# Seven layer norms of an eight-core two-layer transformer kernel: two-step normalisation of the first half, and one bank and one engine for each transposed half

## The edit

Three things change in all seven norms. First, VectorE subtracts the mean from the first half in an instruction of its own, ahead of its wait for the root, and multiplies by the reciprocal afterwards; the second half keeps its single instruction. Second, each transposed half now has a bank of its own and raises `ln_turned` by itself, and VectorE evicts the first half and ScalarE the second at every norm. Third, the first consumer of `xT` waits for half 0 ahead of its first matmul and for half 1 only ahead of its second. At norms C, E and F the copy of the residual stream to `X` now stands behind VectorE's eviction of the first half (C and F had none; at E it stood ahead of it).

```diff
+        LN_BANKS = {LN_A: (7, 6), LN_B: (0, 3), LN_M: (0, 3), LN_C: (0, 3), LN_D: (0, 2), LN_E: (0, 7), LN_F: (0, 7)}
...
# ScalarE
-                def ln_keep(i, bank):
-                    act.wait_ge(s("ln_turned"), i + 1)
-                    A(xT[:, :, :], ps[bank][:, 0:KT * T].rearrange("p (k i) -> p k i", k=KT), ACT.Copy).then_inc(s("ln_kept"), 1)
+                def ln_second_half(i, bank, which=None):
+
+                    act.wait_ge(s("ln_turned"), KT * i + 2)
+                    if which is None:
+                        A(xT[:, 1, :], ps[bank][:, 0:T], ACT.Copy).then_inc(s("ln_half1"), 1)
+                    else:
+                        A(xT[:, 1, :], ps[bank][:, 0:T], ACT.Identity, scale=gb(which, 0, 1), bias=gb(which, 1, 1)).then_inc(s("ln_half1"), 1)
...
# VectorE
                 def ln_norm(i, src):
 
+                    dve.wait_ge(s("ln_var"), i + 1)
+                    c.link(V.tensor_scalar(xn[:, tile(0)], src[:, tile(0)], mv[:, 0:1], None, ALU.subtract))
                     dve.wait_ge(s("ln_std"), i + 1)
                     c.link(V.reciprocal(std[:, 1:2], std[:, 1:2]))
-                    for k in range(KT):
-                        V.tensor_scalar(xn[:, tile(k)], src[:, tile(k)], mv[:, 0:1], std[:, 1:2], ALU.subtract, ALU.mult).then_inc(s("ln_norm"), 1)
-
-                def ln_affine(i, which, bank):
-
-                    dve.wait_ge(s("ln_turned"), i + 1)
-                    V.tensor_scalar(xT[:, 0, :], ps[bank][:, 0:T], gb(which, 0, 0), gb(which, 1, 0), ALU.mult, ALU.add).then_inc(s("ln_affine"), 1)
+                    V.tensor_scalar(xn[:, tile(0)], xn[:, tile(0)], std[:, 1:2], None, ALU.mult).then_inc(s("ln_norm"), 1)
+                    V.tensor_scalar(xn[:, tile(1)], src[:, tile(1)], mv[:, 0:1], std[:, 1:2], ALU.subtract, ALU.mult).then_inc(s("ln_norm"), 1)
+
+                def ln_first_half(i, which=None):
+
+                    bank = LN_BANKS[i][0]
+                    dve.wait_ge(s("ln_turned"), KT * i + 1)
+                    if which is None:
+                        V.tensor_copy(xT[:, 0, :], ps[bank][:, 0:T]).then_inc(s("ln_half0"), 1)
+                    else:
+                        V.tensor_scalar(xT[:, 0, :], ps[bank][:, 0:T], gb(which, 0, 0), gb(which, 1, 0), ALU.mult, ALU.add).then_inc(s("ln_half0"), 1)
...
# VectorE, norm F (C alike, norm E with LNX)
                 ln_norm(LN_F, ps[2][0:T, 0:D])
+                ln_first_half(LN_F)
                 V.tensor_copy(X[:, :], ps[2][0:T, 0:D]).then_inc(s("x_copied"), 1)
...
# TensorE
-                def turn_x(i, bank, other=None):
+                def turn_x(i):
 
                     for k in range(KT):
                         pe.wait_ge(s("ln_norm"), KT * i + k + 1)
-                        at = ps[bank][:, k * T:(k + 1) * T] if other is None or k == 0 else ps[other][:, 0:T]
-                        ins = nc.tensor.transpose(at, xn[:, tile(k)], ident[0:T, 0:T])
-                    ins.then_inc(s("ln_turned"), 1)
+                        nc.tensor.transpose(ps[LN_BANKS[i][k]][:, 0:T], xn[:, tile(k)], ident[0:T, 0:T]).then_inc(s("ln_turned"), 1)
...
+                def half_kept(i, k):
+
+                    pe.wait_ge(s(f"ln_half{k}"), i + 1)
...
# TensorE, norm F (the others alike, in their first pair of matmuls)
-                turn_x(LN_F, 0)
-                pe.wait_ge(s("ln_kept"), LN_F + 1)
+                turn_x(LN_F)
                 for k in range(KT):
+                    half_kept(LN_F, k)
                     ins = mm(ps[1][0:T, 0:E1], xT[:, k, :], cb[:, CB["gate1"] + k * E1:CB["gate1"] + (k + 1) * E1], k == 0, k == KT - 1)
                 ins.then_inc(s("f_logit"), 1)
```

More of the change, by code:

```diff
@@ L238, in _ @@
                 pool.wait_ge(s("cb_loaded"), 16)
-                pool.wait_ge(s("ln_kept"), LN_D + 1)
                 for k in range(KT):
+                    pool.wait_ge(s(f"ln_half{k}"), LN_D + 1)
                     nc.gpsimd.tensor_tensor(qz[:, k], xT[:, k, :].unsqueeze(1).to_broadcast([P, 8, T]),
@@ L254, in ln_sqrt @@
                         A(std[:, 1:2], mv[:, 1:2], ACT.Sqrt, bias=eps[0:T, 0:1]).then_inc(s("ln_std"), 1)
-                def ln_affine(i, which, bank):
-                    act.wait_ge(s("ln_turned"), i + 1)
-                    A(xT[:, 1, :], ps[bank][:, 0:T], ACT.Identity, scale=gb(which, 0, 1), bias=gb(which, 1, 1)).then_inc(s("ln_kept"), 1)
-                def ln_keep(i, bank):
-                    act.wait_ge(s("ln_turned"), i + 1)
-                    A(xT[:, :, :], ps[bank][:, 0:KT * T].rearrange("p (k i) -> p k i", k=KT), ACT.Copy).then_inc(s("ln_kept"), 1)
+                def ln_second_half(i, bank, which=None):
[4 more added lines that the diff above has]
+                        A(xT[:, 1, :], ps[bank][:, 0:T], ACT.Identity, scale=gb(which, 0, 1), bias=gb(which, 1, 1)).then_inc(s("ln_half1"), 1)
                 def split_hi(name):
@@ L273, in _ @@
                 ln_sqrt(LN_A)
-                ln_keep(LN_A, 7)
+                ln_second_half(LN_A, LN_BANKS[LN_A][1])
                 act.wait_ge(s("c_var"), 1)
@@ L325, in _ @@
                 ctx_keep(9)
-                ln_affine(LN_B, LN1, 3)
+                ln_second_half(LN_B, LN_BANKS[LN_B][1], LN1)
                 ctx_keep(10)
@@ L350, in _ @@
                 ln_sqrt(LN_M)
-                ln_affine(LN_M, LN2, 3)
+                ln_second_half(LN_M, LN_BANKS[LN_M][1], LN2)
                 for f in range(FT):
@@ L360, in _ @@
                 ln_sqrt(LN_C)
-                ln_keep(LN_C, 0)
+                ln_second_half(LN_C, LN_BANKS[LN_C][1])
                 act.wait_ge(s("c_logit"), 1)
@@ L373, in _ @@
                 A(v1[:, :, :], ps[5][0:CP, 0:CH * DH].rearrange("p (c d) -> p c d", d=DH), ACT.Copy).then_inc(s("v1_kept"), 1)
-                ln_keep(LN_D, 0)
+                ln_second_half(LN_D, LN_BANKS[LN_D][1])
                 for n in range(2):
@@ L388, in _ @@
                 ln_sqrt(LN_E)
-                ln_affine(LN_E, LNX, 7)
+                ln_second_half(LN_E, LN_BANKS[LN_E][1], LNX)
                 for n in range(2):
@@ L422, in _ @@
                 ln_sqrt(LN_F)
-                ln_keep(LN_F, 0)
+                ln_second_half(LN_F, LN_BANKS[LN_F][1])
                 act.wait_ge(s("f_shifted"), 1)
@@ L482, in _ @@
                 ln_norm(LN_A, X[:, :])
+                ln_first_half(LN_A)
                 dve.wait_ge(s("ctx_loaded"), 16)
@@ L560, in _ @@
                 ln_norm(LN_B, X[:, :])
-                ln_affine(LN_B, LN1, 0)
+                ln_first_half(LN_B, LN1)
                 dve.wait_ge(s("ln_inner"), 1)
@@ L585, in _ @@
                 ln_norm(LN_M, X2[:, :])
-                ln_affine(LN_M, LN2, 0)
+                ln_first_half(LN_M, LN2)
                 dve.wait_ge(s("m_y"), 1)
@@ L591, in _ @@
                 ln_norm(LN_C, ps[6][0:T, 0:D])
+                ln_first_half(LN_C)
                 c.link(V.tensor_copy(X[:, :], ps[6][0:T, 0:D]))
@@ L643, in _ @@
                 ln_norm(LN_D, X[:, :])
+                ln_first_half(LN_D)
                 qv = qsq[:, 512:1024]
@@ L669, in _ @@
                 ln_norm(LN_E, ps[3][0:T, 0:D])
+                ln_first_half(LN_E, LNX)
                 V.tensor_copy(X[:, :], ps[3][0:T, 0:D]).then_inc(s("x_copied"), 1)
-                ln_affine(LN_E, LNX, 0)
                 for n in range(2):
@@ L745, in use, with by_features @@
                     pe.wait_ge(*loaded(name))
-                def turn_x(i, bank, other=None):
+                def turn_x(i):
                     for k in range(KT):
                         pe.wait_ge(s("ln_norm"), KT * i + k + 1)
-                        at = ps[bank][:, k * T:(k + 1) * T] if other is None or k == 0 else ps[other][:, 0:T]
-                        ins = nc.tensor.transpose(at, xn[:, tile(k)], ident[0:T, 0:T])
-                    ins.then_inc(s("ln_turned"), 1)
[L755 to L760, removed]
+                        nc.tensor.transpose(ps[LN_BANKS[i][k]][:, 0:T], xn[:, tile(k)], ident[0:T, 0:T]).then_inc(s("ln_turned"), 1)
+                def half_kept(i, k):
+                    pe.wait_ge(s(f"ln_half{k}"), i + 1)
+                def by_features(bank, col, name, a, step, first=None):
                     for k in range(KT):
+                        if first is not None:
+                            half_kept(first, k)
                         ins = mm(ps[bank][:, col:col + T], w(name, a + k * step, P), xT[:, k, :], k == 0, k == KT - 1)
@@ L784, in _ @@
                 keep_clock(WHILE_NORMED[LN_A])
-                turn_x(LN_A, 7)
+                turn_x(LN_A)
                 keep_clock(2)
-                pe.wait_ge(s("ln_kept"), 1)
                 def qk(bank, name, first, at):
                     use(name)
-                    return by_features(bank, at * T, name, first, P)
+                    return by_features(bank, at * T, name, first, P, LN_A if (bank, at) == (0, 0) else None)
                 for half in range(2):
@@ L808, in _ @@
```

(26 more changed lines are left out.)

## What the kernel has to compute

```python
x = x + attn(_layernorm(x), ...)                       # norm A
x = x + xattn(_layernorm(x), ctx, ctx, ...)            # norms B (twice: outer and ln1) and M (ln2)
x = x + moe(_layernorm(x), ...)                        # norm C: 16 experts, top 4, 2 shared
x = x + linear_attn(_layernorm(x), ...)                # norm D
x = x + xattn1(_layernorm(x), ctx, mask, ...)          # norm E (twice: outer and ln)
x = x + moe1(_layernorm(x), ...)                       # norm F: 8 experts, top 2

def _layernorm(x, eps=1e-5):
    return (x - mean(x)) / sqrt(var(x) + eps)          # over the 256 features
```

## Baseline

| what | value |
|---|---|
| time, median of 3 runs | 239.72 us (238.85 to 240.01) |
| span of the profiled execution, slowest core (core 6) | 236.4 us (no separate time of this execution is recorded) |
| spans of the 8 cores | 233.4 to 236.4 us |
| mean granted TensorE clock, dies 0 and 1 | 0.971 and 0.964 |
| busy: TensorE matmul / VectorE / ScalarE / GpSimd | 92% / 42% / 38% / 8% |
| chain of work that ended last, by engine | PE 77%, DVE 12%, DMA 5%, POOL 2%, ACT 2% |

### Profiler output for the unedited kernel

One profiled execution on the slowest core, in us unless ns is written; L12 is line 12 of the kernel. 1 busy time (PEld: TensorE's weight loads), 2 busy tenths in 40 slices (PEclk: granted clock), 3 DMA queues, 4 the chain that ended last, 5 costly groups with the idle time before them and its releaser, 6 DMA issues.

```text
span 236.4 us, 3613 instructions; the slowest of 8 cores (233.4 to 236.4 us)
## 1 busy us (share of the span) xinstructions
PE 218.4 (92%) x1449; PEld 194.0 (82%) x1449; DVE 100.2 (42%) x257; ACT 90.4 (38%) x217; POOL 18.2 (8%) x22
## 2 busy tenths in 40 slices
PE   7269999896999998999989999999989999999994
PEld 7169577784599988999869899999879789999883
DVE  2045999768241314785645252557343100000000
ACT  3021879333332355100340265676347233323230
POOL 6000016127000000000050000000000000000000
PEclk9858999998899999999999799999999999999999
DMA  6999998508020466345983047800043297889300
GB/s 115 256 401 287 312 360 297 204 7 265 1 90 3 180 227 216 133 177 177 291 281 144 0 172 211 328 1 3 0 164 97 97 340 226 298 295 308 137 0 19
DMA packets 7281, 42.09 MB, mean 178 GB/s; under 512 B 925, under 2 KB 1525, under 8 KB 2914
## 3 DMA queue, kind: packets, MB, share of 16 engines
q1 hardware_dynamic: 7266, 41.88, 52.6%
HBM read 41.76 MB, written 0.11 MB: 177 GB/s over the span
## 4 chain that ended last, share of the span: by engine, by line
PE 77%; DVE 12%; DMA 5%; POOL 2%; ACT 2%; issue 1%; SPq 1%; DVEq 0%
PE bank L171 67%; DMA ring<-w_qk 5%; DVE kz L507 2%; PE bank L1035 2%; DVE xn L454 2%; PE bank L780 2%; POOL prob L227 2%; PE bank L752 1%; DVE prob L519 1%; DVE cT L500 1%; DVE split_lo L477 1%; PE bank L173 1%; PE bank L174 1%; PE bank L175 1%; DVE mx L518 1%
## 5 line engine op out<-in xcount | busy, mean ns | idle before, releaser
L171 PE MATMUL bank<-xT,ring 128*128 128x112 f32 x592 | 71.7, 281 | 7.1 <-DMA ring<-w_qk 6.6
L171 PEld LDWEIGHTS bank<-xT,ring 128*128 128x128 f32 x592 | 70.6, 198 | 8.8 <-DMA ring<-w_qk 6.1
L171 PE MATMUL bank<-ring,hT 128*112 128x256 f32 x196 | 44.5, 379 | 0.0
L171 PEld LDWEIGHTS bank<-ring,hT 128*112 128x112 f32 x196 | 33.7, 177 | 6.6
L433 ACT ACTIVATE hT<-bank,cb_sb 128x112 f32<-128x112 f32 x64 | 17.2, 361 | 30.1 <-PE bank L171 30.0
L737 DVE SCALAR_TENSOR_TENSOR X<-bank,share,X 112x256 f32<-112x256 f32 x8 | 3.9, 484 | 49.6 <-PE bank L171 49.6
L780 PE MATMUL bank<-ident 128*128 128x128 f32 x92 | 15.1, 329 | 1.6 <-POOL ident L218 1.6
L780 PEld LDWEIGHTS bank<-ident 128*128 128x128 f32 x92 | 14.3, 239 | 1.8 <-POOL ident L218 1.6
L688 DVE CUSTOM_DVE_ANT_0 p<-bank,mask_sb 112x375 f32<-112x375 f32 x16 | 8.7, 548 | 8.7 <-PE bank L171 8.6
L171 PE MATMUL bank<-v,p1T 125*112 125x64 f32 x96 | 11.7, 258 | 0.0
L173 PE MATMUL bank<-split_hi,cTs_hi 128*125 128x512 f32 x24 | 11.1, 463 | 0.6 <-DVE split_lo L477 0.6
(11 more groups left out here) (189 smaller groups left out, 281.2 us busy)
## 6 DMA issues: line engine op xcount, KB each, us to landing
ring<-w_e SPq DMA_DIRECT2D x16, 1024.0 KB, 6.3
ring<-w_gu SPq DMA_DIRECT2D x4, 1024.0 KB, 6.4
ring<-w_f SPq DMA_DIRECT2D x3, 1024.0 KB, 6.1
ring<-w_wq SPq DMA_DIRECT2D x2, 1024.0 KB, 10.7
ring<-w_w SPq DMA_DIRECT2D x2, 1024.0 KB, 13.0
ring<-w_dn SPq DMA_DIRECT2D x4, 512.0 KB, 4.7
ring<-w_qk SPq DMA_DIRECT2D x2, 512.0 KB, 8.4
ring<-w_qk SPq DMA_DIRECT2D x1, 1024.0 KB, 13.4
```

Source lines behind the costliest of these rows:

```text
L171: return nc.tensor.matmul(o, left, right, start=start, stop=stop)
```

## Forecast, written ahead of the run

TensorE was taken to wait at norms on a serial chain from statistics to first matmul. Gains of 0.6 us less 0.1 to 0.3 for late reciprocals, about 0.3 us net, gave 239.4 us, range 238.5 to 240.5.

## Measured

Run time went down by 0.61%.

Side by side on one chip, 15 runs each, the changed kernel took 238.34 us (237.72 to 238.96) and the kernel before 240.0 us (238.41 to 244.58). The ratio was 0.9939 with a 95% interval of 0.9925 to 0.9953: faster by 0.6%, or 1.5 us by the ratio. Ratios are taken over fast executions alone: in a slow one the cores of a die run at a lower granted clock, as in two of the 18 executions of the kernel before in the second comparison (258.9 and 270.2 us, granted clocks down to 0.81). The kernel before took 240.0, 237.94 and 238.03 us in the three comparisons, so only ratios and stages are compared across them.

What follows compares the result with a forecast made beforehand.

Steps and rivals of the forecast that it cites:

- the chain from statistics to first matmul: At a norm TensorE idles through a serial chain from statistics to first matmul, about 2.1 us at norm F.
- Early subtraction: At norms C, E and F the reciprocal starts up to 0.1 us later; the step gains nothing or costs 0.1 us.
- Divided eviction with the early matmul at C and F: ScalarE copies 112 columns for 224 while the first half's matmul runs: 0.15 us gained at each of these norms.
- Norm D: Wait at this norm is partly filled by other matmuls, so the split eviction gains only 0.05 us.
- Norm M: Both halves already had two evictors and only the early matmul is new: 0.1 to 0.15 us gained.
- Norm E: Only the early matmul is new, 0.1 to 0.15 us gained; transposes wait for late identity matmuls, so norm speed doesn't matter.
- The strongest counter-case: At norm F TensorE waits for VectorE's late copy to X; with late reciprocals of 0.1 to 0.2 us per norm, 240.9 us.
- A and B: The first of these norms waits for its weights, the second is covered by context matmuls: nothing gained.

Runs made afterwards that it cites:

- second comparison: The changed kernel unaltered, measured again beside the kernel before: 236.96 us against 238.03, ratio 0.9953.
- the old normalisation: Changed kernel, but each half waits for the root and is subtracted and multiplied in one instruction: 237.25 us, ratio 0.9981; measured again, 236.98 us, ratio 0.9957.
- the new normalisation alone: Kernel before with only the first half's mean subtracted during the root; eviction and wait for both halves as before: 238.6 us against 237.94, ratio 1.0027.

## Review

### Why the gain was larger than predicted

The measured outcome: 0.6% faster in the first comparison, 0.5% in the second, of which 1.0 us can be read off the stages of norms C, D, E and F. The main cause is that TensorE's first matmul on the normed tokens now waits for the first transposed half alone, and starts while ScalarE still copies the second. With only that undone, the eviction still divided and the subtraction still early, the kernel took 237.85 us against 237.94 for the kernel before (ratio 1.0006). With that undone, norm C's stage kept 0.09 of its 0.35 us, D's nothing of 0.2 and F's 0.08 of 0.34. With the old normalisation and all else of the change the kernel took 236.98 us, as the whole change did (236.96), beside 238.03 for the kernel before. In another measurement of that kernel, on another chip, the ratio of 0.9981 (0.9949 to 1.0014) settled nothing by itself; the stages were the same both times.

The prediction said 239.4 us, within 0.5% of before, with a range from 238.5 us; the median of 238.34 us lies 0.16 us under that range, and the move of 0.6% is beyond what I had called the likeliest. As a ratio to the 239.72 us that it started from, the range ended at 0.9949, which lies between the 0.9939 and the 0.9953 that were measured. The chain and the early matmul were named rightly, but terms of the sum were mis-sized, and some had the wrong sign or the wrong premise. That the total missed by no more is partly luck, as C, D and F gave more than I had counted and M nothing. One by one:

- That the chain from statistics to first matmul sets the time at C and F held: every gain inside it came out in the stage behind it, 0.35 and 0.34 us.
- Early subtraction, predicted as nothing or a loss of 0.1 us at each of C, E and F: wrong in sign at C and F, where it gained 0.05 to 0.06 us with the new normalisation alone. The reciprocal did start 0.08 us late at C and F. At M and D, where I had expected it at its old time since the source is in SBUF, it was 0.07 to 0.08 us late too. But I took the remaining multiplication for "a whole pass" like the old one. It took 0.29 us instead of 0.41, and the second half started 0.20 us behind it where 0.33 had separated the two. At D, from SBUF, the step costs instead: D to E took 12.97 us with the old normalisation and 13.02 with the new one. In sum it is worth less than could be told in the time, 236.98 against 236.96 us. Part of the shorter multiplication is its source: with one scalar operand and 128 columns, the subtraction took 0.35 us from PSUM and 0.29 from SBUF, and the multiplication from SBUF 0.29. The Trainium skill, "VectorE: DVE Perf Modes", section "Why PSUM operands drop a tier", says that fp32 operands in PSUM are read at the base rate, as PSUM has one read port for this engine where SBUF has two; the durations from PSUM and from SBUF agree in direction.
- Divided eviction with the early matmul at C and F, predicted at 0.15 us each: mis-sized, 0.29 us at each with the old normalisation. The copy shrank from 0.36 to 0.26 us (I had guessed 0.30). The rest, 0.19 us, is the matmul on the first half, half of the 0.39 us from the start of the weight loads of the gate, the small product that picks the experts, to that of the first expert's. By what I gave the copy, 0.15 us left about 0.1 us for it. The Trainium skill, "ScalarE: Activation LUTs", section "Step-by-step: what each stage is for", gives 0.833 ns an element on this engine. By it I estimate 0.09 us for 112 columns fewer, and the 0.10 us of the trace agrees.
- Norm D, predicted at 0.05 us since adding the residual fills part of the wait: mis-sized, 0.2 us. The matmuls there are passes over 256 columns of about 0.24 us each (eight in 1.95 us), and the first two of the eight need only the first half and now begin during ScalarE's copy. With both halves waited for D to E was 13.26 us, no better than before; with the wait for each half it was 13.02.
- Norm M, predicted at 0.1 to 0.15 us: wrong, 0. Two residual additions stand between the transposes and the first matmul and occupy TensorE for just the time in which it could have started early. The block's first matmul started 2.89 us behind the statistics, as before the change (2.88). With the additions left out it started at 2.51 us and the stage was 0.29 us shorter, though 0.76 us of weight loads had gone.
- Norm E, predicted at 0.1 to 0.15 us with the norm's own speed hidden behind late identity matmuls: the size was about right (0.1 us among cores with the same low clock; from the transposes to the first matmul 0.97 us instead of 1.12). The premise holds only at the low clock. The 14 passes of identity matmuls took 2.35 to 3.29 us on the 8 cores before, and 1.81 us on the three cores after that kept a granted clock of 1.00. There the transposes waited for the norm, and E to F took 42.19 to 42.20 us with the new normalisation and 42.25 to 42.27 with the old one.
- The strongest counter-case, 240.9 us since the first expert at F would wait for the copy to X: it didn't happen. The copy was over 0.22 us before the first expert's weight load. Its figure had never been added up from terms.
- A and B gave nothing that could be told from the clock, as predicted.

My sum was 0.6 us less 0.1 to 0.3, so 0.3 to 0.5, of which I took the low end; the stages give 1.0 us. At C and F the step that failed most was pricing the early matmul by its own width instead of by the interval it vacates on TensorE. The clock had no term at all. In the second comparison the average core gained 1.4 us, 0.4 more than the stages give. Of the 24 cores traced in kernels that wait for both halves (the kernel before, the new normalisation alone, both halves waited for), none kept a clock of 1.00 through norm E; of the 40 traced in kernels with the early matmul, 12 did. Why is not shown. The remaining 0.5 us of the first comparison's 1.5 aren't explained by any stage and stay open; the second comparison's 1.1 us doesn't ask for them.

### What to carry to other kernels

Where a short serial chain ends in a matmul over several contraction tiles, let each tile have its own bank, evicting engine and semaphore, and let the consumer wait tile by tile: dividing the copy without dividing the wait kept under a fifth of the gain here (0.17 of 1.0 us, early subtraction included). Price such a step by the time from the start of the dependent group's loads to the next group's (0.39 us for two tiles, of which half moves), and look first for work already put into that gap, which makes the early start worthless. For changes of half a per cent on 8 cores, compare stages between the same two instructions on all cores: where the clock was the same they repeated to 0.02 us, while the whole time moved by 1 us from one execution to the next. Then look at the mean span and the granted clock of every core, as a change can also alter how many cores meet a stretch of low clock.

### What the runs showed of the hardware

- A multiplication of 112x128 values from SBUF took 0.29 us and the scaling from PSUM with two scalar operands 0.41 us, and the distance to the next VectorE instruction was 0.20 us behind the first and 0.33 behind the second. The distance moved the chain more than the reciprocal's delay did.
- On all 8 cores of one program, the one with the new normalisation alone, the end behind the last addition took 3.42 to 3.81 us instead of 2.84 to 2.99, 0.35 us of it (on core 0) before the store was issued. A difference of 0.3% in the whole time came from there, without any change to that part of the kernel's source.
- The granted clock at norm E differed between the cores of one execution of one kernel. On core 0 it was 0.74, 0.50, 0.50 and 0.70 in the stretches of 0 to 2, 2 to 4, 4 to 6 and 6 to 9 us from E's statistics, on core 1 0.60, 0.54, 1.00 and 1.00, and on core 3 1.00 throughout. E to F took 44.84, 43.20 and 42.20 us on them, a spread over twice what the whole change is worth. Ahead of the fall on cores 0 and 1 TensorE had been busy for 3.00 of 3.00 us, with the same matmuls and at the same clock of 1.00 as on core 3, where it did not fall.
- Matmuls that are there to fill a wait can outlast it: the 14 identity passes at norm E took 1.81 us at a granted clock of 1.00 and up to 3.29 us at 0.50, and the transposes then waited for them and not for the norm.
